# Moving a ScalarE cast and a TensorE wait in the second routing pass of a macaron block

**Profiler page.** How to read it: one execution, slowest core, us unless ns; L and a number is a source line. 1 busy time by engine, 2 the same in 40 slices (tenths; PEclk the granted TensorE clock), 3 DMA queues, 4 the chain that set the end, 5 groups by cost and what they waited for, 6 DMA issues and landing times. The chain is left out here.

```text
span 3673.5 us, 55071 instructions
## 1 busy us (share of the span) xinstructions
PE 3184.9 (87%) x19930; PEld 2118.8 (58%) x19930; DVE 2236.6 (61%) x5503; ACT 1339.6 (36%) x2390; POOL 976.5 (27%) x926
## 2 busy tenths in 40 slices
PE   5629998689999999999999999999987777739998
PEld 3428888545555554554645545545543555628887
DVE  6766666466756656656567476576554444366665
ACT  5503333123434334344343343343334333303333
POOL 4324554212112212211211212112110332115554
PEclk7759999779999999999999999999999878859999
DMA  8723331534343433533534434335240644213331
GB/s 280 259 26 97 105 104 54 172 98 133 99 112 112 119 117 101 147 87 91 146 87 116 123 93 135 105 90 135 81 110 33 208 161 138 92 15 107 106 104 43
DMA packets 195909, 416.80 MB, mean 113 GB/s; under 512 B 39718, under 2 KB 48934, under 8 KB 195648
## 3 DMA queue, kind: packets, MB, share of 16 engines
q1 hardware_dynamic: 164992, 345.31, 32.0%
q0 software_dynamic: 29120, 67.45, 5.8%
q10 hardware_dynamic: 1536, 0.53, 0.1%
HBM read 267.27 MB, written 173.80 MB: 120 GB/s over the span
## 5 line engine op out<-in xcount | busy, mean ns | idle before, releaser
L1360 ACT ACTIVATE att_probs<-banks 128x1024 f32<-128x1024 f32 (+3 forms) x768 | 588.8, 813 | 851.6 <-PE banks L1621 849.8
L1467 DVE CUSTOM_DVE_ANT_0 banks<-banks,att_hide_k 128x128 f32<-128x128 f32 (+3 forms) x1024 | 496.1, 502 | 507.0 <-PE banks L1585 502.7
L1585 PE MATMUL banks<-att_ks,att_qs 96*128 96x512 f32 (+3 forms) x1536 | 546.9, 410 | 35.5 <-DVE att_mxp L1467 24.6
L1585 PEld LDWEIGHTS banks<-att_ks,att_qs 96*128 96x128 f32 x1536 | 280.7, 193 | 499.9 <-DVE att_mxp L1467 316.0
L1621 PE MATMUL banks<-att_qs,att_ks 97*128 97x512 f32 (+3 forms) x1536 | 431.3, 382 | 0.2 <-ACT att_probs L1360 0.2
L1470 DVE TENSOR_REDUCE att_mxp<-banks 128x1 f32<-128x512 f32 x512 | 352.0, 687 | 83.6 <-PE banks L1585 82.2
L1299 POOL TENSOR_TENSOR att_ra<-att_ra,att_roped_hi 128x512 fp32r<-128x512 f32 x128 | 160.9, 1277 | 815.8 <-ACT att_roped_hi L1341 815.8
L1641 PE MATMUL banks<-att_probs,att_v 128*32 128x512 f32 (+3 forms) x3072 | 342.2, 518 | 0.3 <-ACT att_acc L1368 0.3
L1641 PE MATMUL banks<-att_probs,att_ones 128*32 128x512 f32 (+3 forms) x3072 | 330.6, 502 | 0.0
L1305 POOL TENSOR_TENSOR att_acc<-att_acc,att_den 128x512 f32<-128x512 f32 x64 | 82.2, 1284 | 724.5 <-DVE att_den L1486 724.5
L1621 PEld LDWEIGHTS banks<-att_qs,att_ks 97*128 97x128 f32 x1536 | 256.8, 197 | 29.7 <-ACT att_probs L1360 16.5
(11 more groups left out here) (224 smaller groups left out, 5658.6 us busy)
## 6 DMA issues: line engine op xcount, KB each, us to landing
att_qs<-rope_tmp SPq DMA_DIRECT2D x96, 512.0 KB, 6.9
att_ks<-rope_tmp SPq DMA_DIRECT2D x96, 512.0 KB, 13.5
ffn_route_x<-x SPq DMA_DIRECT2D x32, 1024.0 KB, 6.7
x_rows<-ffn_route_x SPq DMA_DIRECT2D x32, 1024.0 KB, 6.7
att_wqk<-weight_parts SPq DMA_DIRECT2D x32, 1024.0 KB, 5.4
rope_tmp<-att_roped_hi SPq DMA_DIRECT2D x64, 512.0 KB, 3.0
rope_tmp<-att_ra SPq DMA_DIRECT2D x64, 512.0 KB, 3.0
att_xt<-x SPq DMA_DIRECT2D x16, 1024.0 KB, 9.4
```

What stands on the lines that cost most here:

```text
L1360: nc.scalar.activation(probs[:, t % 2, 2 * hp:2 * hp + 2, first:QB], s_bank[hp][:, :, first:QB], ACT.Exp, scale=SCALE).then_inc(exp_done, 1)
L1467: nc.vector.tensor_tensor_reduce(out=bank, in0=bank, in1=hide_k[:, QB - (k1 - k0):], scale=1.0, scalar=-BIG, op0=ALU.add, op1=ALU.max, acc ...
L1585: nc.tensor.matmul(w_bank[c % 2][:, 0:k1 - k0], qs[0:3 * HD, u.g % 2, h, i * P:(i + 1) * P], ks[0:3 * HD, u.g % 2, h, k0:k1], start=True, ...
```

**Old kernel.**

| what | value |
| --- | --- |
| time, median of 3 runs | 3679.4 us (3674.96 to 3681.76) |
| profiled execution, its time | 3675.17 us |
| profiled execution, its span | 3673.5 us, mean granted clock 0.92 |
| busy over the span | PE 87%, PEld 58%, DVE 61%, ACT 36%, POOL 27% |
| second routing pass, from its first load to its last logits | about 2840 to 3217 us |
| PE, DVE, ACT, POOL busy in 2952 to 2976 us (24 us, about one round) | 17.34, 11.46, 9.08, 7.50 us |
| granted clock and DMA share in the same stretch | 0.78, 0.45 (156 GB/s) |
| start of a residual block on PE, and of the next one | 2956.83 and 2980.60 us |
| start-to-start spacing of its 48 matmuls | 0.43 us for the first 12, about 0.227 us for the rest |
| SyncE issues in a round: x store, piece of expert weights, y load, x load | 2947.47, 2947.87, 2948.42, 2962.36 us |

**Computes.**

```python
def ffn(h):                                  # h: layernormed x, 8192 rows of 512
    logits = h / norm(h) @ router_w          # 8 experts
    rw, sel = top_k(softmax(logits), 2); rw = rw / rw.sum(-1)
    return sum(combine[:, e, None] * (h @ Wa[e] @ Wb[e]) for e in range(8))

x = x + 0.5 * ffn(layernorm(x))
x = x + attention(layernorm(x))              # 16 heads of 32, causal, RoPE, ternary weights q, k, v, o
x = x + 0.5 * ffn(layernorm(x))
```

**Change tried.**

`y_hi(n + 2)` moves within ScalarE's round n from behind `x_turned(n)` to ahead of `normalise(n)`. TensorE's wait for the router weights moves from ahead of `residual(0)` to behind it.

```diff
@@ scalar engine, the rounds
             for n in range(nblocks):
+                if with_o and n + 2 < nblocks:
+                    y_hi(n + 2)
                 normalise(n)
                 if n >= 1:
                     logits_copy(n - 1)
@@
                 if ternary and n >= 1:
                     parts_hi(n - 1)
                 x_turned(n)
-                if with_o and n + 2 < nblocks:
-                    y_hi(n + 2)
                 if n + 1 < nblocks:
                     roots(n + 1)
@@ tensor engine
             pe.wait_ge(zeroed, 2 + KT)
-            pe.wait_ge(wr_loaded, 16)
             if with_o:
                 pe.wait_ge(wo_loaded, 16)
                 residual(0)
+            pe.wait_ge(wr_loaded, 16)
             for n in range(nblocks):
```

**Effect.** Change in run time: -1.8%.

The changed kernel takes 3612.8 us (median of 4, 3609.94 to 3615.32) against 3680.1 us before: ratio 0.9821, 95% interval 0.9807 to 0.9835, so about 67 us less. The prediction was 3580 us with a range from 3560 to 3605 us.

A forecast was written before the change was run, and what follows sets the result against it. The prediction took the loop through y's landing to bound the second routing pass at 16.6 us a round: 14 x (23.8 - 16.6) = 101 us less, 98 net of the edges, 3581 us; predicted 3580, range 3560 to 3605.

The forecast's parts named there:

- The low part ready a round ahead: Second routing pass: cast ahead of normalisation runs during PE's previous residual block, removing the wait, 6.1 us a round.
- this loop would set the rounds: Second routing pass: y load, cast, normalisation, x load, next y load take 15 to 15.5 us; round 16 to 17.5.
- its fixed terms: In that loop: cast 2.2 us, normalisation 2.9 us, x load, next store and weight piece about 1.5 us.
- The landing of y: Second routing pass: y load lands 9 to 11 us after issue, against 8.3 before, as the x load goes just ahead.
- The size of a round before: Second routing pass: a round lasts 23.8 us before the change, applied to 14 rounds against 16.6 us after.
- The clock: Residual blocks: without idle time PE runs at 2.4 GHz, giving back 12 x 0.2 = 2.4 us a round.
- The edges: Start of the pass: some 2 us won on the router-weights wait, about 5 us lost in round 0.
- The way to slower: Second routing pass: y lands 18 us after issue on shared queues, rounds 25 us, 3696 us; slower given 0.02.

**Why the prediction was wrong in size.**

The main cause of the 67 us is the earlier cast of y. Before, TensorE waited 5.6 to 6.4 us in each of 14 rounds (85.0 us in all) for GpSimd's low part of y, which hung on ScalarE's cast late in the round, and after each wait 6 to 14 matmuls ran at the lower clock, 0.43 us apart in place of 0.23. With the cast a round ahead those waits are gone, and the mean round fell from 23.25 to 18.27 us, the pass from 377.0 to 308.4 us. The other part, the moved wait for router weights, gave about 3 us: with it alone the pass took 373.6 us, and the kernel's ratio was 0.9995 (0.9986 to 1.0005). The cast's share, about 65 us of the pass, is the difference between that run and the changed kernel.

The forecast was 98 us. What kept the gain at 67 is a loop that the early cast itself closes: load of y, cast, normalisation, x load, next load of y. It takes 18.3 us a round, because y lands 12.0 us after its issue and not 9 to 11.

Point by point:

- **The low part ready a round ahead: right.** No residual block but the first waits for it in the trace after.
- **That this loop would set the rounds: right, and its fixed terms too.** Cast and normalisation take 5.0 us (I had 5.1), the issues up to the y load 1.5 us (1.5).
- **The landing of y, put at 9 to 11 us: the step that failed.** It was 12.0 us in the median: 11.8 to 12.9 us from issue to landing in the rounds with a weight piece, 11.1 to 12.0 us in those without. Before, y left 14 us ahead of the next x load, and landed in 8.3 us with store and piece ahead of it. In the loop the x load leaves 1.5 us ahead of y. So 2.5 MB stand ahead of y, 2 MB where no piece is loaded. I saw the x load coming, added only 1 to 3 us for it and took the middle. The rounds came out at about 18.9 us with a piece and 17.7 us without one, not 16 to 17.5 us. The 1.2 us between them are 0.55 us for the piece's issue and the rest in y's landing (12.3 against 11.6 us in the mean); no run took the piece away. A run that moved only the y load ahead of the store and the piece had y land in 9.0 us, rounds of 14.8 us, and took 3554.6 us: the place in the burst is what made the landing long.
- **The size of a round before.** I took 23.8 us from one round for all 14; the mean was 23.25. The landing's error is (18.27 - 16.6) x 14 = 23 us, this one 0.55 x 14 = 8 us; together they are the 31 us from the 98 that I forecast to the 67. That they close so well is partly luck: there were 13 full rounds, worth 66.5 us in the traces, where I counted 14, and the edges came out 4 us better.
- **The clock: half right.** I expected the higher level, 2.4 GHz, for the first matmuls of a residual block. In 13 of the 14 blocks behind the first two they were 0.23 us apart from the start; in one, behind a wait of 3.8 us, eight matmuls were 0.43 us apart. But TensorE still waited 0.7 to 4.7 us a round for the normalised x, and the loss moved to the 16 transposes right behind that wait: they took 2.0 us in seven rounds and 2.9 to 3.6 us in seven others, where in the kernel before they took 2.0 us in each of those rounds. The granted clock was 0.95 over 2880 to 3120 us, against 0.82 over 2880 to 3180 us before and 0.99 where the loop was open. I took 12 slow matmuls a round from one block; over the 14 it was 6 to 14.
- **The edges: a little too dear.** From the start of the pass to the first logits copy it was 1.3 us shorter; I had 3 us longer, 2 us won on the router weights and 5 us lost in round 0. With the wait for the router weights alone moved this stretch was 3.1 us shorter, so the early cast cost 1.8 us there and not 5.
- **The way to slower** needed a landing of 18 us. No y load of the pass took over 13.7 us, and none in the rounds over 12.9 us.

That this loop sets the rounds was shown by opening it at two places and shortening it at a third. With the cast behind the normalisation the kernel took 3562.3 us, rounds 14.7 us. With the x load issued a round later, behind y, it took 3562.9 us, rounds 14.9 us. The third is the y load ahead of the store, above: rounds 14.8 us. The remaining 14.7 us are TensorE's own work: with the cast behind the normalisation it was busy for all of the 190 us looked at.

**What to carry to other kernels.**

When an operation that waits for a transfer is moved to the head of an engine's round, everything behind it on that engine waits too. Look whether one of those releases the next transfer; if so, they form a loop whose length is the landing time plus what stands between. Price the landing in the burst that the loop itself makes, not in the trace of before: count the bytes that leave ahead of it, do not leave out those right behind it, and put the load that the loop waits for ahead of stores that nobody waits for. Behind such a fix look for the next collision: here y brought even earlier, its load at the top of SyncE's round, ran GpSimd's subtractions into VectorE's small operations, and the kernel took 3591.9 us; with the cast put behind the normalisation besides, it took 3554.1 us.

**What the runs showed of the hardware.**

VectorE's operations on 128x4 elements grew from 0.16 to as much as 1.1 to 1.3 us while GpSimd subtracted 128x512 tiles, which takes it 1.26 to 1.3 us each, and to 2.3 us beside a subtraction of 128x1024. Each ended 0.02 to 0.03 us after the GpSimd instruction it ran beside, so it waited for that one instruction. In the kernel with the y load at the top of SyncE's round, three such operations in a row took 1.27, 1.21 and 1.22 us. The add of 128x512 with one input in PSUM stayed at 0.67 to 0.69 us throughout, beside GpSimd or not. The kernel before had this in 14 rounds too, within ScalarE's 5.66 us wait for the scales; it cost little there, because TensorE was in its residual block. The longest case is of that kernel, in the 8 rounds with a weight piece:

```profile
2956.73 2.38 POOL L270 TENSOR_TENSOR ffn_wa<-ffn_route_stage,ffn_wa 128x1024 fp32r<-128x1024 f32 x1
...
2956.83 2.30 DVE L398 TENSOR_TENSOR ffn_rstd<-ffn_route_inv,ffn_route_newton 128x4 f32<-128x4 f32 x1
```

The Trainium skill, in SBUF — State Buffer, section Who interferes with whom, states that a VectorE instruction with two SBUF inputs contends with a GpSimd instruction that reads SBUF, that `tensor_scalar` can contend as well, and that one with at most one SBUF input outside the two-port modes does not. The trace agrees for the operations above, and for the `RECIPROCAL` with its one input, 0.18 us beside GpSimd as without it. One operation with two SBUF inputs (line 403) stayed at 0.15 us in the same rounds: it began 0.01 to 0.02 us ahead of the next subtraction.

Transfers of one queue that leave together land in the order of their issue here: x, store, piece and y of the changed kernel took 6.1, 10.3, 11.0 and 12.9 us from their issues, which were 1.5 us apart in all. What leaves right behind a transfer delays it too: with only the x load ahead of it y landed in 7.9 us where the store left 5 to 8 us later, and in 9.0 us where it left 0.5 us later.
